# A Perceiver-like block: self attention from a turned query projection, first value tiles moved ahead, a 128-row bias in the first attention

**Profile.** How to read it: one execution, slowest core, us unless ns; L and a number is a source line. 1 busy time by engine, 2 the same in 40 slices (tenths; PEclk the granted TensorE clock), 3 DMA queues, 4 the chain that set the end, 5 groups by cost and what they waited for, 6 DMA issues and landing times.

```text
span 1699.4 us, 43250 instructions
## 1 busy us (share of the span) xinstructions
PE 1482.4 (87%) x17177; PEld 960.3 (57%) x17177; DVE 1186.7 (70%) x2629; ACT 1052.9 (62%) x2118; POOL 790.7 (47%) x749
## 2 busy tenths in 40 slices
PE   4898898889888966885999999999999999984799
PEld 2565565556655644773455555555555555554698
DVE  3687888888888875525677777777777777774433
ACT  1687787778787872431666666666666666661365
POOL 2687777777777870000444444444444444450000
PEclk9999999999999996898999999999999999996799
DMA  7678878887888776531989999899899898973496
GB/s 202 125 164 171 156 161 175 158 162 164 173 165 164 149 124 220 207 115 23 174 163 163 156 151 173 158 162 163 151 162 164 162 166 156 151 120 110 146 329 223
DMA packets 736508, 275.35 MB, mean 162 GB/s; under 512 B 667994, under 2 KB 725812, under 8 KB 736052
## 3 DMA queue, kind: packets, MB, share of 16 engines
q1 hardware_dynamic: 736308, 272.59, 78.1%
HBM read 92.57 MB, written 12.98 MB: 62 GB/s over the span
## 4 chain that ended last, share of the span: by engine, by line
PE 53%; DVE 15%; ACT 11%; issue 10%; DMA 8%; POOL 2%; SPq 0%; DVEq 0%; POOLq 0%; ACTq 0%
PE ps_ring L1444 13%; PE ps_o L1521 10%; DMA probsT<-expert_w 6%; PE ps_s L1484 5%; PE ps_o L1650 5%; DVE probsT L955 4%; PE ps_s L1492 3%; PE ps_s L1622 3%; DVE vals L955 3%; ACT vals L783 2%; PE ps_s L1401 2%; PE ps_ring L1395 2%; PE ps_o L1444 2%; ACT kT L810 2%; DVE O L1023 2%
## 5 line engine op out<-in xcount | busy, mean ns | idle before, releaser
L1444 PE MATMUL ps_ring<-w,ctxT 128*128 128x512 f16 (+1 forms) x1848 | 363.5, 333 | 22.3 <-DVE kT L969 8.1
L982 DVE CUSTOM_DVE_ANT_0 masked_s<-ps_s,pad,neg 128x896 f32<-128x896 f32 x224 | 256.8, 1147 | 77.4 <-issue 55.0
L1444 PEld LDWEIGHTS ps_ring<-w,ctxT 128*128 128x128 f16 x1848 | 160.9, 98 | 177.8 <-issue 26.7
L718 POOL CAST expert_w<-probs 128x896 f16<-128x896 f32 x112 | 104.3, 931 | 305.7 <-ACT probs L810 305.7
L783 ACT ACTIVATE vals<-ps_ring 128x256 f16<-128x256 f32 (+1 forms) x254 | 121.1, 477 | 196.8 <-PE ps_ring L1444 163.8
L810 ACT ACTIVATE probs<-masked_s,neg 128x896 f32<-128x896 f32 x224 | 233.8, 1044 | 5.0 <-DVE neg L982 4.5
L720 POOL TENSOR_TENSOR expert_w<-probs,expert_w 128x896 f16<-128x896 f32 x112 | 211.8, 1891 | 9.0
L955 DVE SCALAR_TENSOR_TENSOR vals<-ps_ring,vals 128x256 f16<-128x256 f32 (+1 forms) x254 | 137.4, 541 | 93.1 <-ACT vals L783 92.2
L1521 PE MATMUL ps_o<-probsT,vals 128*32 128x128 f16 (+1 forms) x6328 | 163.4, 226 | 40.4 <-DMA probsT<-expert_w 30.3
L1521 PEld LDWEIGHTS ps_o<-probsT,vals 128*32 128x32 f16 (+1 forms) x6328 | 141.6, 106 | 73.3 <-issue 67.7
L955 DVE SCALAR_TENSOR_TENSOR probsT<-ps_ring,probsT 128x384 f16<-128x384 f32 (+1 forms) x224 | 135.8, 617 | 11.2 <-ACT probsT L783 10.5
(11 more groups left out here) (360 smaller groups left out, 2833.1 us busy)
## 6 DMA issues: line engine op xcount, KB each, us to landing
expert_w<-in_L_ffn_W_dram SPq DMA_DIRECT2D x32, 1024.0 KB, 6.3
third<-in_ctx_dram SPq DMA_DIRECT2D x14, 896.0 KB, 6.9
kept_ctxT<-ctxT SPq DMA_DIRECT2D x14, 896.0 KB, 8.5
expert_w<-in_L_ffn_W_in_dram SPq DMA_DIRECT2D x8, 1024.0 KB, 6.8
expert_w<-in_L_ffn_W_out_dram SPq DMA_DIRECT2D x8, 1024.0 KB, 6.0
ctxT<-kept_ctxT SPq DMA_DIRECT2D x14, 512.0 KB, 5.2
ctxT<-kept_ctxT SPq DMA_DIRECT2D x14, 384.0 KB, 4.2
probsT<-expert_w SPq DMA_TRANSPOSE x168, 4.2
```

The costliest lines, as they stand in the source:

```text
L718: pool.tensor_copy(hi, whole(L, h)).then_inc(L.lead, 1)
L982: dve.tensor_tensor_reduce(masked_s[:, n, :], ps_s[:, 1024 * n:1024 * n + BLK], added, 1.0 if L.masked else -1.0, neg[:, (m + 2) % 3, h:h ...
L1444: ins = pe.matmul(dst, ctxT[:, x, c, t * P:(t + 1) * P], w16[:, c, y, half * w:(half + 1) * w], start=i == 0, stop=i == len(passes) - 1 an ...
```

**Starting point.**

- time, median of 3 runs: 1703.25 us (1698.12 to 1705.79)
- the profiled execution: 1701.17 us, span 1699.4 us
- TensorE busy: 1482.4 us, 87%
- VectorE busy: 1186.7 us, 70%
- ScalarE busy: 1052.9 us, 62%
- GpSimd busy: 790.7 us, 47%
- DMA, mean: 162 GB/s
- granted clock of TensorE, mean of the span: 0.955

**Computes.**

```python
# first cross attention (16 heads of 16; query is the normalized x)
q = _split_heads(query @ Wq + bq)
k = _split_heads(key @ Wk + bk)
v = _split_heads(value @ Wv + bv)
scores = einsum('bhqd,bhkd->bhqk', q, k) / sqrt(D_K)
scores = where(mask == 0, -1000000000000.0, scores)
out = einsum('bhqk,bhkd->bhqd', softmax(scores), v)
return out.transpose(0, 2, 1, 3).reshape(B, Sq, D_MODEL) @ Wo + bo

# second cross attention (16 heads of 64)
q = _split_heads(xn @ Wq)
kv = xn @ Wkv
k, v = _split_heads(kv[..., :INNER]), _split_heads(kv[..., INNER:])
mem = _split_heads(memories @ Wm)
k = concatenate([k, mem], axis=2)
v = concatenate([v, mem], axis=2)
attn = softmax(einsum('bhid,bhjd->bhij', q, k) * scale)
out = einsum('bhij,bhjd->bhid', attn, v)
return out.transpose(0, 2, 1, 3).reshape(b, n, h * d) @ Wo + bo
```

**Change tried.** In the self attention the query is no longer projected as rows and turned later: it is projected turned only, each head twice, one copy in either half of the partitions, and ScalarE and VectorE split this into the two half-precision parts that the second attention uses. Scores, maxima, exponentials, turns and products run in two halves of eight heads; ScalarE takes the exponentials straight from PSUM, head by head, with the maximum as bias and the sum as a second output. The first seven value tiles of the second attention are projected among this work, the first of them during the layer norms, into another buffer and with another order of the ring's banks in this stretch; two tiles are left after it.

In the first attention the bias product has 128 rows, of which two hold the bias and the rest zeros. A group of heads is weighted one period later, but right behind that period's scores and ahead of its other work. GpSimd converts the next block's mask one head earlier.

```diff
+        self.start = 1 if self.crossbar else 0
+        self.banks_first = {g: self.banks[g] for g in self.before}
+        if self.crossbar:
+            self.banks_first.update({("natural", 0, t): bank for t, bank in enumerate((0, 1, 2, 0, 0, 1, 2))})
+            self.banks_first.update({("natural", 1, t): t for t in range(self.ahead)})
...
     def weighted_at(self, h):
 
-        return (h - 7) // self.together if (h - 7) % self.together == 0 else None
+        late = 8 if self.masked else 7
+        return (h - late) // self.together if (h - late) % self.together == 0 else None
...
-        bk16 = sb("bk16", [2, D], FP16)
+        bk16 = sb("bk16", [P, D], FP16)
         bkf = sb("bkf", [2, 3 * D])
         ident16 = sb("ident16", [P, P], FP16)
-        ones16 = sb("ones16", [2, P], FP16)
+        ones16 = sb("ones16", [P, P], FP16)
...
+        q_self = kflat[:, 0:2048].rearrange("p (h q) -> p h q", h=HEADS)
+        turned_self = kflat[:, 2048:4096]
...
+        def half_scores(i):
+
+            return ps_s[:, i * 1024:(i + 1) * 1024].rearrange("p (c t k) -> p t c k", c=2, t=4)
...
-                        if i == half and L.masked and kind != "final":
+                        if i == half - 1 and L.masked and kind != "final":
                             mask_convert(b + 1, (m + 1) % 3)
...
             ln_root("x1")
+            first_values(L1, (0,))
             ln_root("xm")
-            after(act, "x1.qkT")
-            act.activation(k_self, ps_s[:, 1024:2048].rearrange("p (t n) -> p t n", t=8),
-                           ACT.Copy).then_inc(stage("x1.k_self"), 1)
+            first_values(L1, (1, 2, 3))
+            for i in range(2):
+                heads = slice(8 * i, 8 * i + 8)
+                after(act, f"x1.qT{i}")
+                act.activation(q16[:, heads, 0, :], q_self[:, heads, :], ACT.Copy).then_inc(stage(f"x1.hi{i}"), 1)
             after(act, "x1.proj")
             act.activation(v_self[:, :], ps_o[:, :], ACT.Copy).then_inc(stage("x1.v_self"), 1)
-            softmax_exps("x1.self", wide_a)
+            for i in range(2):
+                after(act, f"x1.max{i}")
+                for h in range(8 * i, 8 * i + 8):
+                    ins = act.activation(wide_a[:, h * P:(h + 1) * P], half_scores(i)[:, h % 8 // 2, h % 2, :], ACT.Exp,
+                                         bias=neg[:, 0, h:h + 1], accum_out=den[:, h:h + 1])
+                ins.then_inc(stage(f"x1.exps{i}"), 1)
+            first_values(L1, (4, 5, 6))
+            after(act, "x1.turned1")
+            act.activation(turned_self[:, 1024:2048], ps_s[:, 1024:2048], ACT.Copy).then_inc(stage("x1.turned1.sb"), 1)
+            after(act, "x1.self_pv1")
+            act.activation(O[:, 512:1024], ps_o[:, 512:1024], ACT.Copy).then_inc(stage("x1.start1"), 1)
             cross(L1)
...
+            link(dve.memset(bk16[:, :], 0.0))
...
-            take("xm.xT", xT[:, :, :], ps_ring[:, 0:D].rearrange("p (c n) -> p c n", c=DC))
+            first_values(L1, (0,))
+            take("xm.xT", xT[:, :, :], ps_s[:, 0:D].rearrange("p (c n) -> p c n", c=DC))
+            first_values(L1, (1, 2, 3))
             arrived(dve, "x1big")
-            after(dve, "x1.qkT")
-            dve.tensor_scalar(qT[:, :, :], ps_s[:, 0:1024].rearrange("p (t n) -> p t n", t=8), 0.125, None,
-                              ALU.mult).then_inc(stage("x1.qT"), 1)
-            after(dve, "x1.proj")
-            link(dve.tensor_scalar(qn, ps_ring[:, :], 0.125, None, ALU.mult))
-            link(dve.tensor_copy(qhi, qn))
-            link(dve.tensor_tensor(qlo, qn, qhi, ALU.subtract))
-            after(dve, "x1.self_scores")
-
-            link(dve.tensor_copy(wide_a.rearrange("p (t c k) -> p c t k", t=8, c=2),
-                                 ps_s[:, :].rearrange("p (c t k) -> p c t k", t=8, c=2)))
-            softmax_head("x1.self", wide_a, HEADS, P, neg[:, 2, :], den[:, :])
-
-            view = qx.rearrange("p (h turn half d) -> p h turn half d", h=HEADS, turn=2, half=2)
-            for i, part_of_q in enumerate((qhi, qlo)):
-                for half in range(2):
-                    ins = dve.tensor_copy(view[:, :, i, half, :], part_of_q.rearrange("p (h d) -> p h d", h=HEADS))
-            ins.then_inc(stage("x1.qx"), 1)
-            take("x1.turned", wide_b, ps_s[:, :])
-            after(dve, "x1.self_pv")
-            dve.tensor_copy(O[:, :], ps_o[:, :]).then_inc(stage("x1.start"), 1)
-            after(dve, "x1.qxT")
-            dve.tensor_copy(q16[:, :, :, :].rearrange("p h t q -> p (h t q)"), ps_s16[:, :]).then_inc(stage("x1.q16"), 1)
-            after(dve, "x1.start")
+            for i in range(2):
+                after(dve, f"x1.qd{i}")
+                dve.tensor_scalar(q_self[:, 8 * i:8 * i + 8, :], ps_s[:, i * 1024:(i + 1) * 1024].rearrange("p (h q) -> p h q", h=8), 0.125, None,
+                                  ALU.mult).then_inc(stage(f"x1.qT{i}"), 1)
+            after(dve, "x1.kT")
+            dve.tensor_copy(k_self, ps_ring[:, :].rearrange("p (t n) -> p t n", t=8)).then_inc(stage("x1.k_self"), 1)
+            for i in range(2):
+                after(dve, f"x1.self_scores{i}")
+                dve.tensor_reduce(neg[:, 0, 8 * i:8 * i + 8].rearrange("p (t c) -> p t c", c=2), half_scores(i), AX.X,
+                                  ALU.max, negate=True).then_inc(stage(f"x1.max{i}"), 1)
+            for i in range(2):
+                heads = slice(8 * i, 8 * i + 8)
+                after(dve, f"x1.hi{i}")
+                ins = dve.tensor_tensor(q16[:, heads, 1, :], q_self[:, heads, :], q16[:, heads, 0, :], ALU.subtract)
+            ins.then_inc(stage("x1.q16"), 1)
+            after(dve, "x1.turned0")
+            dve.tensor_copy(turned_self[:, 0:1024], ps_s[:, 0:1024]).then_inc(stage("x1.turned0.sb"), 1)
+            first_values(L1, (4, 5, 6))
+            after(dve, "x1.self_pv0")
+            dve.tensor_copy(O[:, 0:512], ps_o[:, 0:512]).then_inc(stage("x1.start0"), 1)
+            after(dve, "x1.start1")
             cross(L1)
...
+                if group is not None and L.masked:
+                    weighted(L, b, m, h, group)
...
-                if group is not None:
+                if group is not None and not L.masked:
                     weighted(L, b, m, h, group)
...
+            def first_values(L, tiles):
+
+                for t in tiles:
+                    project_keys(L, 0, t, L.at_first(("natural", 0, t)))
...
-                for g in L.before:
-                    if g[0] == "natural":
-                        project_keys(L, g[1], g[2], L.at_first(g))
+                if not L.crossbar:
+                    first_values(L, range(TILES))
+                for t in range(L.ahead):
+                    project_keys(L, 1, t, L.at_first(("natural", 1, t)))
...
-            turn_norm("xm.xT", "xm.affine", xm)
+            for r in range(2):
+                pe.wait_ge(ctxT_in[r], 16)
+            after(pe, "x1.w16")
+            first_values(L1, (0, 1))
+            pe.wait_ge(y_added, 8)
+            first_values(L1, (2,))
+            after(pe, "xm.affine")
+            turn(xm, ps_s[:, 0:D], DC).then_inc(stage("xm.xT"), 1)
+            first_values(L1, (3,))
             arrived(pe, "x1big")
             arrived(pe, "x1")
             after(pe, "xm.xT.sb")
+            for i in range(2):
+                for h in range(8 * i, 8 * i + 8):
+                    for c in range(DC):
+                        for copy in range(2):
+                            ins = pe.matmul(ps_s[64 * copy:64 * copy + 64, h * P:(h + 1) * P], WQ1[:, c, h * 64:(h + 1) * 64],
+                                            xT[:, c, :], start=c == 0, stop=c == DC - 1)
+                ins.then_inc(stage(f"x1.qd{i}"), 1)
+            out_of_ring(L1, [L1.at_first(("natural", 0, t)) for t in (3, 1, 2)])
             for t in range(8):
-                cut = slice(t * P, (t + 1) * P)
-                project(ps_s[:, t * P:(t + 1) * P], lambda c: WQ1[:, c, cut], lambda c: xT[:, c, :])
-                ins = project(ps_s[:, 1024 + t * P:1024 + (t + 1) * P], lambda c: WKV1[:, c, cut],
-                              lambda c: xT[:, c, :])
-            ins.then_inc(stage("x1.qkT"), 1)
+                ins = project(ps_ring[:, t * P:(t + 1) * P], lambda c: WKV1[:, c, t * P:(t + 1) * P], lambda c: xT[:, c, :])
+            ins.then_inc(stage("x1.kT"), 1)
             for g in range(2):
                 ins = project(ps_o[:, g * 512:(g + 1) * 512], lambda c: xT[:, c, :],
                               lambda c: WKV1[:, c, 1024 + g * 512:1024 + (g + 1) * 512])
-            for g in range(2):
-                ins = project(ps_ring[:, g * 512:(g + 1) * 512], lambda c: xT[:, c, :],
-                              lambda c: WQ1[:, c, g * 512:(g + 1) * 512])
             ins.then_inc(stage("x1.proj"), 1)
-            after(pe, "x1.qT")
             after(pe, "x1.k_self")
-
-            for t in range(8):
-                for c in range(2):
```

(132 more changed lines are left out.)

**Effect.** The edit saved 3.0% of the run time.

The kernel went from 1703.73 us (median of 4 runs) to 1650.86 us (1646.74 to 1654.95), a ratio of 0.9695 with a 95% interval of [0.9655, 0.9734]: 3.05% less, about 52 us. The profiled execution has a span of 1644.9 us.

A forecast was written before the change was run, and what follows sets the result against it. Both changed stretches were taken to lie on the path that sets the end, with VectorE limiting most of each first-attention block. About 20 us from the self attention plus 5 and 10 gave 1703 - 35 = 1668 us, 8 in 10 for 1645 to 1688.

The forecast's parts named there:

- gain of 20 us in the self attention: Self attention up to the second attention's first scores: savings of 28 us less 8 us for the doubled query.
- 15 in the first attention: First attention: 5 us from full bias rows and 10 us from weighting behind the next scores.
- the doubled query: Self attention: 64 products of 64 columns at 0.2 us, 12.6 us where 4.8 stood, an added cost.
- Nine tiles to two: End of the self attention: nine value tiles fill 18.3 us, two left behind get 4 us, saving 14.
- The stretch from the last projection to the products with the values: Self attention softmax: from 18 to 12 us, without shift, PSUM copy and sum, despite sixteen small exponentials.
- The query as rows: Self attention: projecting the query as rows, 3.45 us, goes away.
- the query's turn and copy: Self attention: turn and copy of the split query, 4.7 us, go away.
- 5 for the bias: First attention: full rows remove 42.5 us of TensorE idle time ahead of 196 bias products; 5 us counted.
- 10 for the order of the weighting: First attention: weighting behind the next scores lets VectorE use part of 21.8 us of waits; 10 us counted.
- TensorE does not set the pace of most of a block: First attention: VectorE, 80 to 89% busy, limits most of each block, so only 5 us of 42.5 counted.
- VectorE works through the waits for turned weights: First attention: VectorE works during part of these waits, 21.8 us in eleven; 10 us counted.

**Why the time fell by 52 us: right in direction, with a mis-sized query.**

**Main cause.** The larger part is the self attention ahead of the second attention. With that part of the change alone the kernel took 1669.11 us against 1699.82, ratio 0.9813 [0.9779, 0.9846], 31 to 32 us of about 52. In the traces, the stretch from the last expert's sum to the first scores of the second attention fell from 67.1 to 37.6 us, and the second attention itself from 734.5 to 730.1. About half of the stretch's gain hangs on the seven value tiles put among it: with all nine put behind it again, and the ring's three banks used in strict turn, the changed kernel took 1668.68 us instead of 1650.86, and the stretch 51.9 us.

**Forecast and outcome.** The forecast was 1668 us, between 1645 and 1688, from a gain of 20 us in the self attention and 15 in the first attention. The time of 1650.86 us lies inside, 17 us below the likeliest value, and the gain in the self attention was half as large again as forecast.

**The step that was mis-sized: the doubled query.** The forecast priced each of the 64 products of 64 columns at 0.2 us, from sixteen other products that took 3.16 us before, so 12.6 us where half of 9.51 us had stood, a loss of 7.8. They took 7.14 us, and the keys, the other half, 3.77: together 1.4 us more than the 9.51 before. That is 6.4 of the some 9 us by which the forecast of this stretch was too small. The row that gave the price, the products with the values, had been taken at a granted clock of 0.59; in the changed kernel the same sixteen products took 1.99 us at 1.00, 0.12 us each. The 9.51 us had been taken at a lowered clock as well. In the kernel before, TensorE was busy for 0.7 of the 6.4 us of layer norms, and its granted clock then averaged 0.77 of full speed while it projected query and keys; its two levels are 1.2 and 2.4 GHz, so the stretch mixes both. In the lines below the granted clock is the third number from the end (stretch, length, busy times of TensorE, its weight loads, VectorE, ScalarE and GpSimd, clock, DMA share, GB/s). The kernel before, layer norms, query and keys, then softmax and products with the values:

```profile
745.00:751.40 6.40, 0.72 (x3) 0.35 (x3) 4.44 (x14) 0.41 (x2) 0.00 (x0) 0.81 0.00 0
751.40:760.90 9.50, 9.50 (x65) 9.50 (x66) 0.00 (x0) 0.00 (x0) 0.00 (x0) 0.77 0.01 2
...
767.80:786.00 18.20, 5.47 (x50) 5.04 (x50) 15.91 (x12) 4.20 (x3) 0.00 (x0) 0.72 0.00 0
786.00:789.10 3.10, 3.10 (x33) 2.77 (x34) 0.00 (x0) 0.00 (x0) 0.00 (x0) 0.59 0.03 5
```

The changed kernel, from the layer norms through the query, and then the softmax and the products with the values:

```profile
723.70:730.80 7.10, 5.69 (x28) 2.29 (x28) 6.14 (x17) 1.97 (x5) 0.00 (x0) 1.00 0.00 0
730.80:737.90 7.10, 7.10 (x130) 6.93 (x129) 1.95 (x3) 1.65 (x2) 0.00 (x0) 1.00 0.79 150
...
745.10:755.70 10.60, 8.21 (x67) 5.20 (x66) 7.74 (x8) 10.38 (x38) 0.00 (x0) 1.00 0.00 0
755.70:758.60 2.90, 2.00 (x33) 1.78 (x34) 0.69 (x1) 0.60 (x1) 0.00 (x0) 1.00 1.17 112
```

The tiles fill the layer norms (5.69 of 7.10 us busy) and the softmax (8.21 of 10.60), and in this execution the clock stays at 1.00. For the query, that it is the clock was shown: with all tiles behind the self attention it took 9.44 us at a clock of 0.76, and with products added around the layer norms that nobody reads it took 7.14 us at 1.00. So of the 5.5 us between 12.6 and 7.14, the tiles ahead of the query bought 2.3; the other 3.2 lay in a price from a row at 0.59, a lower clock than the query had even without the tiles. The Trainium skill, TensorE: Matmul & The Clock Gate, Part 1, says that the array's default state is throttled and that activity releases it; the traces here agree for the query, with 0.76 after an idle stretch and 1.00 after a busy one. They do not show that the filled softmax holds the clock each time. With the self attention's part of the change alone, softmax and then products with the values read:

```profile
769.60:780.10 10.50, 8.15 (x66) 5.15 (x66) 7.74 (x8) 10.38 (x38) 0.00 (x0) 1.00 0.00 0
780.15:783.51 3.36, 3.34 (x32) 2.94 (x32) 0.69 (x1) 0.00 (x0) 0.00 (x0) 0.56 1.04 104
```

The same code, busy for 8.15 of 10.50 us before, ran these products at 0.56 in 3.36 us, where the changed kernel's trace has 1.99 at 1.00.

**The other terms of the self attention.** Nine tiles to two was forecast as 14 us. On the path, nine tiles and their waits took 18.3 us and two took 2.75, but 4.5 us of the moved ones stand on the path elsewhere (1.47 and 0.61 us ahead of the query, 0.50 and 1.90 behind the exponentials), so the chain shows 11 us. Put back, they cost 14.3 us of the stretch, 2.3 of it by the query's clock. Part of the old 18.3 us was the order of the ring's banks, 0, 0, 1, 1, 2, 0, 1, 1, 1: a bank used twice in a row waits for both copies of the tile before it. In strict turn, nine tiles took 8 us, and the transfer that turns the last tile's keys was then what the first scores waited for. The stretch from the last projection to the products with the values was forecast to shrink from 18 to 12 us and took 10.6, with 2.4 us of tile copies in it. The query as rows, 3.45 us, went as forecast. From the start of the products with the values to the first tile behind them, which holds the query's turn and copy (4.7 us), 7.9 us became 2.9. Along the chain the gain adds up: 15.5 us for the tiles behind, 7.6 in the softmax, 5.0 from the products with the values to the first tile, 3.45 for the query as rows, less 1.4 for doubled query and keys and 0.8 for layer norms that now hold a tile, some 29 us.

**The first attention.** The forecast of 15 us, 5 for the bias and 10 for the order of the weighting, holds within the intervals, its parts as well as their sum; they are too wide to tell the split. The 128-row bias alone gave 7 us (ratio 0.9957 [0.9936, 0.9979], 4 to 11 us). It removed all 42.5 us of idle time ahead of the two-row products, and two waits of TensorE grew by 17 us in return, for turned weights from 21.8 to 32.0 us and for a bank of the ring to be copied out from 7.3 to 14.3. That fits the reasoning that TensorE does not set the pace of most of a block. That VectorE sets it is not shown: its own idle time ahead of the row maximum grew with this edit, from 30.6 to 39.2 us. The Trainium skill, TensorEngine Tiling (Array Packing), Key Properties, says that changing the tiling mode drains TensorE; the trace agrees in so far as 0.22 us of idle time stood ahead of each two-row product and none ahead of a 128-row one; whether a two-row product counts as another mode, no run here shows. The weighting behind the next scores alone gave 7 to 8 us (0.9952 [0.9931, 0.9974], 4 to 12 us). Its mechanism, that VectorE works through the waits for turned weights, is not shown: VectorE's idle time ahead of the row maximum fell from 30.6 to 23.1 us with this edit alone, but only from 39.2 to 36.6 where the 128-row bias was in already, and it is 29.7 us in the changed kernel. Both edits together gave 0.9924 [0.9897, 0.9952], 13 us (8 to 17).

**What stays open.** The self attention alone and the two edits of the first attention together multiply to 0.9739 (0.9813 times 0.9924); the whole change has 0.9695 [0.9655, 0.9734]. The difference, some 7 us, is inside what these intervals leave, so whether the earlier mask conversion gave some microseconds, or nothing, isn't settled; it was not run alone. The traces don't settle it either: three executions with the changed first attention ended it at 622.9, 626.0 and 628.7 us, one without the earlier mask conversion at 632.1, two of the first attention as before at 645.5 and 647.3. With the bias alone it ended at 633.2 and with the weighting alone at 635.6, so in these traces the two edits together save little more than either, and the earlier mask conversion may hold more than nothing; but executions of the same first attention differ by up to 5.8 us.

**What to carry to other kernels.**

A stage of small dependent steps between two dense ones lost twice here: by its own waits, and by TensorE's clock. Work of the next stage that depends on nothing there belongs into it, and a price read from a row in such a stage should be taken with the clock of that row. Idle time removed on an engine that doesn't set the pace can come back in good part as other waits: of 42.5 us here, about 7 were gained.

**What the runs showed of the hardware that was not expected.**

Added products without any use shortened a stretch: 51.9 us became 49.6 with 24 of them, since the 64 full-precision products behind them went from 9.44 us at a granted clock of 0.76 to 7.14 at 1.00. And at a clock of 1.00, four times as many products of half the width took only 1.9 times as long: 64 with weights of 64 columns for the doubled query 7.14 us, sixteen with weights of 128 columns for the keys 3.77, all in full precision and over the same 128 rows of x. In two executions of the same self attention, with TensorE busy for 8.21 of 10.60 and 8.15 of 10.50 us just before, the products with the values ran at a clock of 1.00 in one (1.99 us) and 0.56 in the other (3.36 us); why is not shown.
